# Feed-forward in units of one tile, a search step in one operation, and VectorE taking the second half's feed-forward out of PSUM

## The diff under test

The feed-forward of a pair becomes eleven units (four `up`, seven `down` tiles) which lists of numbers place between the other work. Of the first half, 17 units come ahead of the second half's projection, some between its tiles (`WHILE`), and 16 places after its last tile. Of the second half, two or three units follow each round of the search (`ROUND`), one stands between masks and ranks, and the rest follows the ranks. The second half's transposes for the projection go one tile at a time, through one bank of PSUM, and the projection goes through one other.

A round's new threshold is made by one operation (shift, then exclusive-or) from the count as a float's bits; the running bits are brought up to date while the next count is under way, and constants in the digit table take out what the float's exponent adds. Counts alternate between two banks of PSUM.

The second half's `down` result is taken out of PSUM by VectorE, with the bias added, where ScalarE copied it and GpSimd added the bias. The last multiply and the last addition are both VectorE's for every pair, where GpSimd made half of the additions; the stores follow one semaphore.

```diff
+UP_AT, DOWN_AT = (0, 1, 6, 7), (2, 3, 4, 5, 8, 9, 10)
+STEP = 11
+Y_ROUND = {5: (HP, 0), 7: (HP, 1), 9: (HP + 1, 0)}
+Y_LATE = {2: (NP - 2, 0), 3: (NP - 2, 1), 5: (NP - 1, 0), 6: (NP - 1, 1)}
+BEFORE = STEP + 6
+WHILE = [18, 20, 21, 23, 25, 28, HP * STEP]
+ROUND = [0, 0, 2, 5, 7, 10, 12, 15, 17, 20, 22, 24, 25, HP * STEP]
...
+            def ffn(h, i0, i1):
+                for j in range(i0, i1):
+                    g, i = HP * h + j // STEP, j % STEP
+                    if i in UP_AT:
+                        if (g + 1) % HP:
+                            up(g + 1, UP_AT.index(i))
+                    else:
+                        down(g, DOWN_AT.index(i))
...
-            for g in range(2):
-                for part in range(4):
-                    pair(g, part)
-            transposes(5, 1)
+            ffn(0, 0, BEFORE)
+            transposes(5, 1, 0, 1)
             for k in range(NT):
+                if k + 1 < NT:
+                    transposes(5, 1, k + 1, k + 2)
                 project(1, k)
-                if 1 <= k <= 4:
-                    pair(2, k - 1)
-                elif k > 4:
-                    down(3, k - 5)
+                ffn(0, WHILE[k - 1] if k else BEFORE, WHILE[k])
             transposes(6, 1)
...
-            r = 0
-            for q in range(4):
-                up(HP, q)
-            for g in range(HP, NP):
-                for part in range(4):
-                    if r < len(RADIX):
-                        radix(r)
-                    elif r == len(RADIX):
-                        masks()
-                    elif r == len(RADIX) + 1:
-                        ranks()
-                    pair(g, part)
-                    r += 1
+            up(HP, 0)
+            up(HP, 1)
+            for r in range(len(RADIX)):
+                radix(r)
+                if r == 0:
+                    up(HP, 2)
+                    up(HP, 3)
+                ffn(1, ROUND[r], ROUND[r + 1])
+            masks()
+            ffn(1, ROUND[-3], ROUND[-2])
+            ranks()
+            ffn(1, ROUND[-2], ROUND[-1])
...
-            for g in range(0, NP, 2):
-                pool.wait_ge(y_w, g // 2 + 1)
-                t = T[:, :, 2 * g:2 * g + 2, :]
-                g_.tensor_tensor(t, t, RES[:, :, 2 * g:2 * g + 2, :], ALU.add).then_inc(o_done, 1)
...
+            def y_out(g, s):
+                k0, k1 = (0, 4) if s == 0 else (4, NT)
+                dve.wait_ge(y_mm, 2 * g + s + 1)
+                if (g, s) == (HP, 0):
+                    dve.wait_ge(res_b, 4)
+                row = BROW[:, 3:5, :].rearrange("p a c -> p (a c)").unsqueeze(1).broadcast_to([TT, k1 - k0, 2 * CH])
+                v_.tensor_tensor(T[:, k0:k1, 2 * g:2 * g + 2, :].rearrange("p k a c -> p k (a c)"),
+                                 PS[0:TT, YB0 + s, 0:128 * (k1 - k0)].rearrange("p (k m) -> p k m", m=128),
+                                 row, ALU.add).then_inc(y_dv, 1)
+
             def digit(r):
+                if r in Y_ROUND:
+                    y_out(*Y_ROUND[r])
+                if 0 < r:
+                    if r > 1:
+                        digit_added(r - 1)
+                    if r + 1 < len(RADIX):
+                        link(v_.tensor_tensor(NEXT, BITS, DIG[:, r + 1:r + 2], ALU.bitwise_xor))
                 dve.wait_ge(rad_mm, r + 1)
...
-                else:
-                    link(v_.tensor_scalar(KEY[:, 0:1], PS[:, 7, 0:1], -float(1 << RADIX[r]), None, ALU.add))
-                    link(v_.tensor_tensor(BITS, BITS, KEY[:, 0:1], ALU.bitwise_xor))
+                elif r + 1 < len(RADIX):
+                    link(v_.scalar_tensor_tensor(out=KEY[:, 0:1], in0=RBITS[r % 2], scalar=RADIX[r], in1=NEXT,
+                                                 op0=ALU.logical_shift_left, op1=ALU.bitwise_xor))
+
+            def digit_added(r):
+                link(v_.scalar_tensor_tensor(out=BITS, in0=RBITS[r % 2], scalar=RADIX[r], in1=BITS,
+                                             op0=ALU.logical_shift_left, op1=ALU.bitwise_xor))
...
-            for g in range(0, NP, 2):
-                weighted(g).then_inc(y_w, 1)
-                link(weighted(g + 1))
-                t = T[:, :, 2 * g + 2:2 * g + 4, :]
-                v_.tensor_tensor(t, t, RES[:, :, 2 * g + 2:2 * g + 4, :], ALU.add).then_inc(o_late, 1)
+            for g in range(NP):
+                if g in Y_LATE:
+                    y_out(*Y_LATE[g])
+                link(weighted(g))
+                t = T[:, :, 2 * g:2 * g + 2, :]
+                v_.tensor_tensor(t, t, RES[:, :, 2 * g:2 * g + 2, :], ALU.add).then_inc(o_done, 1)
```

More of the change, by code:

```diff
@@ L165, in tower @@
         EQR = CM[:, 3 * N:4 * N]
-        KEY = sb("KEY", [128, 4], I32)
+        KEY = sb("KEY", [128, 6], I32)
+        BITS, NEXT = KEY[:, 4:5], KEY[:, 5:6]
         CNT = sb("CNT", [128, 2])
         GRP = sb("GRP", [128, NB])
-        BITS = PS[:, 7, 8:9].bitcast(I32)
+        RBITS = [PS[:, 6 + i, 0:1].bitcast(I32) for i in range(2)]
+        UNIT = sb("UNIT", [128, 3])
         WTOK = sb("WTOK", [TT, NT, NB])
@@ L245, in tower @@
         y_ev = sem("y_ev")
+        y_dv = sem("y_dv")
         y_b = sem("y_b")
@@ L248, in tower @@
         w_ev = sem("w_ev")
-        y_w = sem("y_w")
         o_done = sem("o_done")
-        o_late = sem("o_late")
         stored = sem("stored")
@@ L406, in turned, with turn_bank, project_bank @@
             return (q + 1) * UNITS + h * NT
+        def turn_bank(r, h, k):
+            if (r, h) == (5, 1):
+                return 6
+            return (6 if (r, h) == (6, 1) else 2) + (turned(r, h) + k) % 2
+        def project_bank(h, k):
+            return 7 if h == 1 else 6 + k % 2
         def by_dve(r, h):
@@ L501, in _ @@
             sp.dma_start(W2[:, :, :], w2.rearrange("(r p) m -> p r m", r=2)).then_inc(mlp_in, 16)
[L502 to L506, removed]
+            for g in range(NP):
+                sp.wait_ge(o_done, g + 1)
+                for a in range(2):
+                    sp.dma_start(out_v[:, :, 2 * g + a, :], T[:, :, 2 * g + a, :]).then_inc(stored, 16)
             sp.wait_ge(stored, 16 * NB)
@@ L696, in transposes @@
                         normed(pe, max(r - 1, 0), h, k)
-                    b = 2
                     if r >= 5 and h == 1:
-                        b = 6
                         pe.wait_ge(w_ev, NT * (r - 4))
-                    if k >= 2:
+                    if (r, h) == (5, 1):
+                        if k > 0:
+                            evicted(pe, r, h, k - 1)
+                    elif k >= 2:
                         evicted(pe, r, h, k - 2)
@@ L705, in transposes @@
                     for g in range(HP):
-                        last = nc.tensor.transpose(PS[:, b + n % 2, TT * g:TT * g + TT],
+                        last = nc.tensor.transpose(PS[:, turn_bank(r, h, k), TT * g:TT * g + TT],
                                                    T[:, k, 8 * h + 2 * g:8 * h + 2 * g + 2, :], IDENT[0:TT, 0:TT])
@@ L795, in project @@
                     pe.wait_ge(tok_ev, 2 * UNITS + 51)
-                if w >= 2:
+                if h == 1:
+                    pe.wait_ge(w_ev, w)
+                elif w >= 2:
                     pe.wait_ge(w_ev, w - 1)
-                if h == 1:
-                    all_evicted(pe, 5, h)
                 for g in range(HP):
-                    last = mm(PS[0:TT, 6 + w % 2, 128 * g:128 * g + 128], UC[:, HP * h + g, TT * k:TT * k + TT],
+                    last = mm(PS[0:TT, project_bank(h, k), 128 * g:128 * g + 128], UC[:, HP * h + g, TT * k:TT * k + TT],
                               WL[:, 2, :], start=True, stop=True)
@@ L830, in radix @@
                 pe.wait_ge(cnt_rd, r + 1)
-                mm(PS[:, 7, 0:1], SUMM[:, 0:128], CNT[:, 1:2], start=True, stop=True).then_inc(rad_mm, 1)
+                mm(PS[:, 6 + r % 2, 0:1], SUMM[:, 0:128], CNT[:, 1:2], start=True, stop=True).then_inc(rad_mm, 1)
             def masks():
@@ L863, in up, with down @@
                        start=True, stop=True).then_inc(f_mm, 1)
-            def down(g, s):
+            def down(g, k):
+                s = k // 4
                 n = 2 * g + s
[L867 to L884, removed]
+                if k == 0:
+                    pe.wait_ge(f_ev, 8 * g + 8)
+                if k % 4 == 0 and n >= 2:
+                    if n < 2 * HP + 2:
+                        pe.wait_ge(y_ev, n - 1)
+                    else:
+                        pe.wait_ge(y_dv, n - 2 * HP - 1)
+                for a in range(2):
+                    c0 = 128 * (k - 4 * s) + 64 * a
+                    for r in range(2):
+                        last = mm(PS[0:TT, YB0 + s, c0:c0 + 64], HID[:, g % 2, 2 * a + r, TT * k:TT * k + TT], W2[:, r, :],
+                                  start=(r == 0), stop=(r == 1))
+                if k in (3, NT - 1):
+                    last.then_inc(y_mm, 1)
+            def ffn(h, i0, i1):
[4 more added lines that the diff above has]
```

(100 more changed lines are left out.)

## What the kernel has to compute

```python
h = h + _L0_attn_ref(_layernorm(h), ...)          # the mixer; it ends with  h @ Wout.T + bout
h = h + _L0_ffn_ref(_layernorm(h), ...)

def _L0_ffn_ref(x, attention_mask, wr, br, w1, b1, w2, b2):
    b, s, d = x.shape                             # 16, 784, 64
    weights = (jnp.einsum('bsd,do->bso', x, wr) + br)[..., 0]
    k = max(1, int(CAPACITY * s))                 # CAPACITY = 0.5
    kk = k - 1 if k > 1 else 1                    # 391
    _, idx = jax.lax.top_k(weights, k)
    sel_idx = idx[:, :kk]
    sel = jnp.take_along_axis(x, sel_idx[:, :, None], axis=1)
    h = jax.nn.gelu(jnp.einsum('bkd,dh->bkh', sel, w1) + b1)
    y = jnp.einsum('bkh,hd->bkd', h, w2) + b2
    w_sel = jnp.take_along_axis(weights, sel_idx, axis=1)
    y = y * w_sel[..., None]
    batch_idx = jnp.arange(b)[:, None]
    processed = jnp.zeros_like(x).at[batch_idx, sel_idx].set(y)
    return processed + x
```

## Where the time went without the edit

| | |
|---|---|
| time, median of 3 runs | 642.05 us (639.87 to 650.37) |
| the profiled execution's own time | 638.41 us |
| its span in the profile | 636.6 us |
| TensorE busy | 519.3 us (82%) |
| VectorE busy | 438.0 us (69%) |
| ScalarE busy | 266.8 us (42%) |
| GpSimd busy | 162.4 us (26%) |
| chain that ended last | PE 60%, DVE 17%, ACT 14%, issue 3%, DMA 2%, POOL 2% |

### Profiler output for the unedited kernel

The page is one execution under the profiler, slowest core; times in us unless marked ns, Lnnn a source line. Parts: engine busy times, 40 slices in busy tenths (PEclk is TensorE's granted clock), DMA queues, the critical chain, the costliest instruction groups (busy, mean ns, idle before and its releaser), DMA issues.

```text
span 636.6 us, 11938 instructions
## 1 busy us (share of the span) xinstructions
PE 519.3 (82%) x4534; PEld 440.4 (69%) x4534; DVE 438.0 (69%) x1435; ACT 266.8 (42%) x753; POOL 162.4 (26%) x140
## 2 busy tenths in 40 slices
PE   2698985999988299699998998998845989699950
PEld 2565555999988288577788787787734769377950
DVE  2346663655658968935888889879699937746391
ACT  3543330131220042248658658757724562344100
POOL 5011104000000500504335335335324300442143
PEclk9989897999997779689999999999996979779655
DMA  8874102300000000000020030000000000000009
GB/s 187 195 167 122 32 1 58 62 1 1 1 1 2 0 1 3 0 1 2 2 52 10 1 56 6 2 14 3 2 1 1 2 0 1 2 2 1 1 6 196
DMA packets 35107, 19.00 MB, mean 30 GB/s; under 512 B 33112, under 2 KB 33560, under 8 KB 35048
## 3 DMA queue, kind: packets, MB, share of 16 engines
q1 hardware_dynamic: 33928, 17.81, 12.9%
q0 software_dynamic: 224, 0.19, 0.2%
q10 hardware_dynamic: 896, 0.20, 0.2%
HBM read 11.32 MB, written 3.21 MB: 23 GB/s over the span
## 4 chain that ended last, share of the span: by engine, by line
PE 60%; DVE 17%; ACT 14%; issue 3%; DMA 2%; POOL 2%; SPq 1%; POOLq 0%; DVEq 0%; ACTq 0%
PE PS L874 8%; PE PS L657 8%; ACT XTB L1003 7%; PE PS L631 7%; PE PS L649 6%; PE PS L733 6%; PE PS L706 4%; ACT UC L959 4%; DVE POS L1343 3%; PE PS L552 3%; PE PS L564 3%; PE PS L862 3%; PE PS L744 3%; PE PS L541 2%; DVE UC L1246 2%
## 5 line engine op out<-in xcount | busy, mean ns | idle before, releaser
L1168 POOL TENSOR_TENSOR BIG<-BIG,XTB 112x512 f32<-112x512 f32 x56 | 71.7, 1281 | 128.1 <-ACT XTB L1003 128.1
L1343 DVE BATCH_NORM_STATS2 POS<-BIG 112x6 f32<-112x64 f32 x672 | 92.8, 210 | 15.6 <-POOL BIG L1168 14.7
L706 PE MATMUL PS<-IDENT,BIG 112*128 112x112 f32 x392 | 61.1, 301 | 44.9 <-DVE BIG L1387 29.6
L1003 ACT ACTIVATE XTB<-PS,ZT 112x64 f32<-112x64 f32 x448 | 96.5, 399 | 2.9 <-PE PS L657 2.5
L706 PEld LDWEIGHTS PS<-IDENT,BIG 112*128 112x128 f32 x392 | 46.7, 162 | 56.8 <-DVE BIG L1387 39.4
L959 ACT COPY UC<-PS 128x448 f32<-128x448 f32 x84 | 55.0, 729 | 63.1 <-PE PS L706 63.1
L657 PE MATMUL PS<-SWD,UC 128*112 128x128 f32 x448 | 68.2, 285 | 1.1 <-ACT XTB L1003 1.1
L948 ACT ACTIVATE UC<-XS,BIAS 128x784 f32<-128x784 f32 x24 | 22.6, 948 | 94.1 <-DVE XS L1308 94.1
L657 PEld LDWEIGHTS PS<-SWD,UC 128*112 128x112 f32 x448 | 53.4, 176 | 8.2 <-ACT XTB L1003 1.7
L874 PEld LDWEIGHTS PS<-R,XS 128*112 128x112 f32 x448 | 54.2, 207 | 2.2 <-issue 1.7
L874 PE MATMUL PS<-R,XS 128*112 128x64 f32 x448 | 55.7, 292 | 0.0
(11 more groups left out here) (187 smaller groups left out, 823.4 us busy)
## 6 DMA issues: line engine op xcount, KB each, us to landing
XS<-in_x SPq DMA_DIRECT2D x16, 588.0 KB
XS<-R SPq DMA_DIRECT2D x8, 448.0 KB, 8.0
out<-BIG SPq DMA_DIRECT2D x16, 196.0 KB, 3.7
POS<-in_pos SPq DMA_DIRECT2D x1, 392.0 KB, 13.8
R<-in_L_ffn_w SPq DMA_DIRECT2D x3, 64.0 KB, 2.2
CM<-in_L_attn_Dm ACTq DMA_DIRECT2D x4, 32.0 KB, 9.2
CM<-in_L_attn_Bm SPq DMA_DIRECT2D x4, 32.0 KB, 11.1
DIG<-in_digit SPq DMA_DIRECT2D x8, 0.7 KB, 4.4
```

The costliest lines, as they stand in the source:

```text
L706: last = nc.tensor.transpose(PS[:, b + n % 2, TT * g:TT * g + TT], T[:, k, 8 * h + 2 * g:8 * h + 2 * g + 2, :], IDENT[0:TT, 0:TT])
L1003: ins = nc.scalar.activation(GEL[:, n % 2, CH * b:CH * b + CH], PS[0:TT, DIRECT_BANK[u], CH * b:CH * b + CH], ACT.Gelu, bias=ZT[:, s % 2, ...
L1168: g_.tensor_tensor(tv, tv, GEL[:, u % 2, :].rearrange("p (b c) -> p b c", b=8), ALU.add).then_inc(gel_used, 1)
L1343: ins = v_.bn_stats(ST[:, h, 8 * k + b, :], src[:, k, 8 * h + b, :])
```

## Forecast, written ahead of the run

From the second half's projection onward TensorE, VectorE and the tail with GpSimd were taken to bound the time in turn; 5 + 8 + 3 + 4 = 20 us saved gave 622 us, between 612 and 632, faster by over 2% with 0.82.

## Timing with the edit

Faster: a run takes 2.7% less time than it did.

The changed kernel took 623.93 us (median of 4, 622.37 to 627.08); the kernel before, on the same chip, 642.97 us (4 runs, 639.87 to 650.37). The ratio is 0.9726, 95% interval 0.9662 to 0.9789: faster by 2.7%. All ratios here are of undisturbed executions (at most 1.5% above the fastest of the same kernel, which leaves out the one of 650.37 us), each against the kernel before run beside it. Brackets behind a ratio are its 95% interval, brackets behind a time the lowest and highest execution.

A forecast was written before the change was run, and what follows sets the result against it.

The forecast's parts named there:

- The tail: From the first multiply to the span's end: 31.6 us become 24 with VectorE taking over; 4 us booked of 7.
- a holding-up by TensorE: Behind the ranks: 13 tiles and two up units, some 22 us of TensorE work, would hold up the last groups.
- The norm: Second half's norm: kept-back feed-forward tiles fill TensorE's 4.70 us wait before the last transposes; about 5 us gained.
- The search: Search rounds: shorter VectorE waits for count products and fewer small operations, less a little for PSUM takeovers; 8 us gained.
- smaller units can give back 11.0 - 4.7 = 6.3 us: Search: VectorE waits 11.0 us for ten count products behind whole feed-forward groups; smaller units save 6.3 us.
- the shorter step of the search: Each search round: two small operations of 0.16 us and their hand-overs leave; part of the 8 us.
- Masks and ranks: Ahead of the rank products: one tile of 8 matmuls replaces 24 matmuls of 4.72 us; 3 us gained.
- The rival: Some 75 one-tile units pay 0.2 us hand-overs and kept-back tiles end later: 641 us; within 2% 0.15, slower 0.03.
- TensorE's slower pace: Around the second half's norm: at this pace kept-back tiles end later than before, helping eat the gain, leaving 641 us.

## Looking back

### Why the prediction was right in its time and wrong in its parts

The forecast was 622 us, faster by over 2%; measured were 623.93 us and 2.7%. The main cause of the gain is the tail (the last multiplies, additions and stores), which VectorE took over whole: put into the kernel before alone, it brought a ratio of 0.9847 (629.33 us against 638.04), and with the tail alone put back the changed kernel took 638.26 us, ratio 0.9987, no gain at all. TensorE's last matmul ended at about the same time in the two traces, 613.0 and 614.4 us; what follows it fell from 23.6 to 10.8 us. The second cause is the shorter stretch around the second half's norm, 10.1 us in the two traces, of which 7.9 us were lost again in the search. Only the sum of the forecast was close, and that is in part luck: forecast were 5, 8, 3 and 4 us, the traces show 10.1, -7.9, 6.1 and 5.8, together 14.1, while the medians differ by 19.0 (17.6 by the ratio). Where the other 3 to 5 us lie no trace shows.

**The tail, forecast 4 us (7 us less a holding-up by TensorE).** The step held; its size was too small. From the first multiply to the end of the span the traces show 31.6 us before and 25.9 after, 5.8 less. The mechanism was as told: before, the first of the last additions, on GpSimd, stood in order behind the last pair's bias, the first store left 14.3 us after the first multiply, and the end waited for stores in one block; after, the first store leaves 2.3 us behind that multiply. The holding-up is there as well, one wait of 2.53 us for a kept-back tile; with the tail changed alone in the kernel before, where fewer tiles stand behind the ranks, the same stretch took 22.5 us.

**The norm, forecast 5 us.** The direction held, the term was mis-sized, because it was read from the wrong engine. The forecast priced TensorE's wait of 4.70 us ahead of the last transposes. VectorE's norm is what that wait was for, and VectorE had itself stood 9.79 us ahead of its first addition of the projection, because 22 units and all seven tiles of transposes came first; after, that wait is nil. The first addition before, and after:

```profile
520.70 0.69 DVE L1434 TENSOR_TENSOR BIG<-PS,BIG 112x512 f32<-112x512 f32 x1 [9.79 <-PE PS L801]
```

```profile
513.58 0.68 DVE L1456 TENSOR_TENSOR BIG<-PS,BIG 112x512 f32<-112x512 f32 x1
```

VectorE's waits for the projection add up to 13.4 us before and 1.8 us after, and the stretch became 10.1 us shorter. In the one trace with the units placed as before, they were 9.2 us and the stretch 6.1 us longer than after; the times of that kernel do not part it from the change.

**The search, forecast 8 us to be gained; 7.9 us were lost.** This is the step that failed: "smaller units can give back 11.0 - 4.7 = 6.3 us", from VectorE's waits for the count products, 11.0 us before. It counted the matmuls ahead of each count product and took their pace as given. The change left only two up units after the first count product, while VectorE needed 4.4 us to form the next count; TensorE stood still for 2.99 us, the granted clock fell from 1.00 to 0.50 (2.4 to 1.2 GHz) and stayed there for about 30 us. At that pace two or three units a round are too many: VectorE's waits for the products grew from 11.0 to 16.5 us, and the shorter step of the search was worth nothing there. Filling the two waits with matmuls that nobody reads brought the search from 42.6 to 29.2 us and the kernel to 615.73 us (ratio 0.9674, its interval overlapping that of the change); moving units into them brought 27.8 us and 606.20 us (ratio 0.9519, clear of it, though one execution of four took 623.91 us); even the old, larger groups, which fill the wait with four up units, gave 32.6 us and 616.24 us. So most of the expected saving was there, behind the clock: against the 34.7 us before, the searches of 29.2 and 27.8 us are 5.6 and 7.0 us shorter.

The Trainium skill, "TensorE: Matmul & The Clock Gate", section "What's actually happening", has the array at 1.2 GHz when idle and released to 2.4 GHz by activity. The fall behind the 2.99 us wait agrees with it; the 30 us at 0.50 with TensorE busy 4.00 of every 4 us do not show the release that one would expect from it.

**Masks and ranks, forecast 3 us.** Right in its mechanism, and somewhat small: from the last count product to the first rank product 11.97 us became 7.24, as one tile stands ahead of the ranks in place of three (0.98 us of matmuls in place of 4.72). The clock has a part in it as well: the products for the masks ahead of that tile, before and after, ran at a clock of 0.74 and 1.00 from 592 to 596 us.

```profile
591.45 5.80 PE L838 MATMUL PS<-IDENT,CM 128*112 128x16 f32 x42 [0.33 <-DVE CM L1477]
```

```profile
591.73 4.30 PE L856 MATMUL PS<-IDENT,CM 128*112 128x16 f32 x42 [0.20 <-DVE CM L1535]
```

Another 1.4 us came behind the ranks: an addition of 112x112 that took 1.71 us beside GpSimd's bias took 0.28 us without it.

**The rival, a hand-over of 0.2 us for each small unit.** It did not show: no wait is marked in TensorE's rows from 512.4 to 539.4 us, where single units stand between transposes and projections, and the ten kept-back tiles at the end of it took 8.08 us for 80 matmuls, the 0.10 us each that the larger parts have at the same clock. TensorE's slower pace, the other half of that rival, came in the search and not in the kept-back tiles.

### What to carry to other kernels

When work is moved out of a stretch to fill a wait elsewhere, look at what it leaves behind: a new standstill of TensorE can be paid at the wait and then again in the pace of what follows (here 2.99 us, and 13.5 us of search), so place units so that the first long wait is filled first. Read the wait of every engine in the stretch, not only that of the busiest one: here VectorE's waits, 13.4 us before and 1.8 after, foretold the 10.1 us better than TensorE's 4.70. A helper that works in order should not hold the first result of a tail behind the last input.

### What the runs showed of the hardware

The clock can stay at half for long under load: 30 us at 0.50 in the changed kernel, with TensorE counted as busy all the time; in the kernel before it was 0.50 from 596 to 612 us, TensorE again busy 4.00 of every 4 us. Why it stays down no run here shows. With the waits at the start of the search filled, it stayed at 1.00 through the search.

A small operation of VectorE can be held by a large one of GpSimd. Timeline of VectorE and GpSimd after, at the first digit:

```profile
549.31 6.14 POOL L1185 TENSOR_TENSOR BIG<-BIG,BROW 112x896 f32<-112x896 f32 x3
551.51 1.93 DVE L1518 TENSOR_TENSOR KEY<-KEY,DIG 128x1 int32<-128x1 int32 x1
```

An exclusive-or of one element a partition took 1.93 us and ended at 553.44, as GpSimd's second piece did (an estimate, as three pieces stand in one row: 549.31 plus two thirds of 6.14 is 553.40); single-input operations of that size beside it took 0.15 us. It lengthened the very wait in which the clock fell. By itself it cost no more: with that wait filled by unread matmuls it took 1.94 us just the same, and the search 29.2 us. The Trainium skill, "SBUF — State Buffer", section "Who interferes with whom", says that a VectorE instruction with two inputs in SBUF contends with a GpSimd instruction that reads SBUF, and that the later one waits to the end of the other; these rows agree, and so does the tail of the kernel before, where VectorE's last multiplies and additions took up to 2.9 us beside GpSimd against 1.09 us alone.
